# Second attention of a two-layer decoder: unshifted scores in a ring of three banks, one minimum per head, turned minima behind the first scores, VectorE's other work reordered

## What was changed

The pair of score banks becomes a ring of three (head k of slot n lies in bank (4 n + k) mod 3), and the minimum is taken head by head, 512 columns at a time. TensorE waits for the one bank that it needs. To have a bank for that, `psM` (turned rows, projected rows) loses its own and becomes the second half of `psO`, so `values` gains waits for the readers of that half, and the turn of the output's norm goes to `psA`. TensorE's slot begins with the first scores; the turned values and then the turned minima follow. The shifted scores' last matmul comes ahead of the unshifted ones' in each pair. The output projection and the norm behind it move by a batch, with the last ones in a new function `last`. VectorE's minima stand between its other steps in a new order: head 0, shift, head 1, divide, heads 2 and 3, and then the rest; the gathered rows are added two batches ahead, half in slot 2 and half in slot 3. The copy of the projected keys (with its bias) moves from ScalarE to VectorE, and the rounding and its rest are done for queries and keys apart. GpSimd issues three batches of gathers ahead of the first norm, not two, and no longer hands them over: VectorE waits for the DMAs itself.

```diff
-        psS = ph.ps("psS", [P, 2, 512])
+        psS = ph.ps("psS", [P, 3, 512])
-        psM = ph.ps("psM", [P, 512])
+        psM = psO[:, S:2 * S]
...
             def first_scores(b, p, new, lagging):
...
-                        pe.wait_ge(low_done, n * 2)
+                    if n:
+                        pe.wait_ge(low_done, n * 4 - 1)
...
-                            score(psS, c, blk, qk4[rows, p, 0, at], qk4[rows, p, 1, :])
+                            score(psS[:, (4 * n + c) % 3, :], blk, qk4[rows, p, 0, at], qk4[rows, p, 1, :])
...
                 for c in range(2):
+                    if lagging:
+                        near(psZ[:, c, :], 4 * G + 2 + c, z_done)
                     if new:
-                        near(psS, c, 4 * p + c, s_done)
-                    if lagging:
-                        near(psZ, c, 4 * G + 2 + c, z_done)
+                        near(psS[:, (4 * n + c) % 3, :], 4 * p + c, s_done)
...
             def second_scores(b, p, new, lagging):
-                    pe.wait_ge(low_done, n * 2 + 1)
+                    pe.wait_ge(low_done, n * 4 + 1)
...
+                if p == 0 and b >= 2:
+                    pe.wait_ge(y_used, b - 1)
+                if p == 2 and prep:
+                    pe.wait_ge(cur_ready, b + 2)
+                if p == 3 and b:
+                    pe.wait_ge(oc_kept, b)
                 for j in range(BT):
                     for hh in range(4):
                         mm = pe.matmul(psO[hh * VW:(hh + 1) * VW, 0:S], v_aug[:, j, 4 * G + hh, :], probT[:, p % 2, hh, j, :],
...
             def slots(b, new, prep, has_unit):
                 for p in range(4):
-                    if has_unit(p, 1):
-                        turn_lows(b, p)
                     if new or has_unit(p, 2):
                         first_scores(b, p, new, has_unit(p, 2))
+                    turned_free(n)
                     if has_unit(p, 3):
-                        turn_values(b, p, has_unit(p, 1))
+                        turn_values(n)
+                    if has_unit(p, 1):
+                        turn_lows(n)
+                    if p == 0 and b >= 2:
+                        output(b - 2)
+                    if p == 2 and prep:
+                        ln_in.turn(pe, b + 1, psM)
+                    if p == 3 and b:
+                        turn_rows(b - 1)
...
+                    if new and p == 1:
+                        value_rows(b)
                     if prep and p == 2:
                         project(b + 1)
+                    if p == 3 and b >= 2:
+                        ln.turn(pe, b - 2, psA)
                     if has_unit(p, 2):
-                        values(b, p)
+                        values(b, p, prep)
...
-            def keep_qk(b):
+            def keep_q(b):
                 nc.scalar.activation(qk[:, 0, :], psA[:, 0:S], ACT.Identity, bias=bq_scaled[:], scale=-SCALE).then_inc(qk_ready, 1)
-                nc.scalar.activation(qk[:, 1, :], psA[:, S:2 * S], ACT.Identity, bias=g.bqk1[:, 1:2]).then_inc(qk_ready, 1)
...
+            def round_part(b, k):
+                act.wait_ge(qk_ready, b * 2 + 1 + k)
+                nc.scalar.copy(qk_hi[:, k, :], qk[:, k, :]).then_inc(hi_done, 1)
...
-                    dve.wait_ge(gathered, b + 1)
+                    dve.wait_ge(fetched[b % 4], 16 * 2 * BT * (b // 4 + 1))
...
+            def keep_k(b):
+                dve.wait_ge(qk_ready, b * 2 + 1)
+                v.tensor_scalar(qk[:, 1, :], psA[:, S:2 * S], g.bqk1[:, 1:2], None, ALU.add).then_inc(qk_ready, 1)
...
+            def low_of(n, k):
+                dve.wait_ge(s_done, n * 4 + k + 1)
+                v.tensor_reduce(low[:, n % 2, :, :].rearrange("p i (h r) -> p h i r", h=4)[:, k, :, SHIFT],
+                                psS[:, (4 * n + k) % 3, :].rearrange("p (i s) -> p i s", i=BT), AX.X, ALU.min).then_inc(low_done, 1)
...
+                    if prep and p == 3:
+                        split_lo(b + 1, 1)
+                    if new:
+                        low_of(n, 0)
                     if has_unit(p, 1):
                         shift(b, p)
+                    if new:
+                        low_of(n, 1)
+                    if p == 0 and b >= 2:
+                        choice_kept(b - 2)
+                    if has_unit(p, 3):
+                        divide(b, p)
+                    if new:
+                        low_of(n, 2)
+                        low_of(n, 3)
+                    if p == 2 and b >= 2:
+                        ln.apply(dve, b - 2)
+                    if prep and p == 2:
+                        keep_k(b + 1)
+                        split_lo(b + 1, 0)
+                    if b + 2 < B and p >= 2:
+                        add_choice(b + 2, p - 2)
+                    if prep and p == 0:
+                        statistics(b + 1)
+                    if prep and p == 1:
+                        ln_in.apply(dve, b + 1)
...
+                    if p == 1 and b >= 2:
+                        out_statistics(b - 2)
...
             fetch(0)
             fetch(1)
-            hand_over(0)
+            fetch(2)
+            ln_in.rstd(pool, 0)
```

More of the change, by code:

```diff
@@ L1619, in spread_parts, with score, near @@
                 mm.then_inc(spread_done, 1)
[L1621 to L1628, removed]
+            def score(at, blk, left, right):
+                pe.matmul(at[:, blk * S:(blk + 1) * S], left, right, start=(blk == 0), stop=False, skip_group_check=True)
+            def near(at, head, done):
+                blocks = at.rearrange("p (b x) -> p b x", x=P)[:, 0:4:3, :]
+                pe.matmul(blocks, g.distance[:, 0, 0:P], g.slopes[:, head, :].unsqueeze(1).to_broadcast([P, 2, P]),
                           start=False, stop=True, skip_group_check=True).then_inc(done, 1)
@@ L1714, in turn_values, with turn_lows, turn_rows, output @@
                 mm.then_inc(ot_done, 1)
+            def turn_lows(n):
+                pe.wait_ge(low_done, n * 4)
+                for i in range(BT):
+                    mm = pe.transpose(psT[:, i * P:(i + 1) * P], low[:, (n + 1) % 2, i, :], g.ident[:])
+                mm.then_inc(lowt_done, 1)
+            def turn_rows(b):
+                pe.wait_ge(o_norm, b * 4 + 4)
+                for i in range(BT):
+                    mm = pe.transpose(psM[:, i * P:(i + 1) * P], o_rows[:, i, :], g.ident[:])
+                mm.then_inc(oc_done, 1)
+            def output(b):
+                pe.wait_ge(oc_kept, b + 1)
+                for i in range(BT):
+                    mm = pe.matmul(psM[:, i * P:(i + 1) * P], o_cols[:, i * P:(i + 1) * P], g.wo1[:], start=True, stop=True)
+                mm.then_inc(y_done, 1)
+            def value_rows(b):
+                for j in range(BT):
+                    mm = pe.matmul(psA[:, j * P:(j + 1) * P], cur[:, j * P:(j + 1) * P], g.wqkv1[:, 2, :], start=True, stop=True)
+                mm.then_inc(v_done, 1)
             def context_keys():
@@ L2012, in slots, with last @@
-                    if p == 3 and old:
-                        out_statistics(b)
-                    if p == 3 and not new:
-                        ln.apply(dve, b - 1)
+                    if p == 1 and b >= 2:
+                        out_statistics(b - 2)
+            def last():
+                choice_kept(B - 1)
+                out_statistics(B - 1)
+                ln.apply(dve, B - 1)
             rounds_of_four(dve, first, slots)
+            last()
         @block.gpsimd
```

208 lines of the change are left out of this document (79 added, 129 removed).

## What the kernel has to compute

```python
h = layernorm(x)                                   # x already holds the experts' output of layer 0
q, k, v = split(h @ qkv_w.T + qkv_b)               # 16 heads of 8 features
s = (q @ k.T) * 8**-0.5 - 0.5**head * abs(i - j)   # [head, 256 queries, 256 keys]
x = x + softmax(s, axis=-1) @ v @ out_w.T + out_b
```

## The kernel as it stood

| | |
|---|---|
| time, three runs | 1540.22 us median (1539.47 to 1541.39) |
| profiled execution, its own time | 1542.66 us |
| profiled execution, its span | 1540.9 us |
| TensorE busy over the span | 1435.6 us (93%) |
| VectorE, ScalarE, GpSimd busy | 1069.3, 1006.1, 501.3 us |

### Profiler output for the unedited kernel

How to read it: one execution, slowest core, us unless ns; L and a number is a source line. 1 busy time by engine, 2 the same in 40 slices (tenths; PEclk the granted TensorE clock), 3 DMA queues, 4 the chain that set the end, 5 groups by cost and what they waited for, 6 DMA issues and landing times. The chain is left out here.

```text
span 1540.9 us, 36073 instructions
## 1 busy us (share of the span) xinstructions
PE 1435.6 (93%) x11636; PEld 1104.1 (72%) x11683; DVE 1069.3 (69%) x3463; ACT 1006.1 (65%) x2667; POOL 501.3 (33%) x860
## 2 busy tenths in 40 slices
PE   7999999999999977789999979999999978999998
PEld 5777777777777744468999956666666646777797
DVE  6777677777677747566666637888888855774665
ACT  6888788888778726426666656667777755663454
POOL 4333233333333316303333222322333205541133
PEclk9999999999999989688999988999999998997999
DMA  7000000000000031101111210000000000000000
GB/s 222 2 2 2 2 2 2 2 2 1 2 2 2 1 164 35 48 4 45 47 49 46 47 61 15 14 12 14 15 15 15 9 1 1 2 2 0 4 24 28
DMA packets 34011, 37.07 MB, mean 24 GB/s; under 512 B 5440, under 2 KB 29504, under 8 KB 32944
## 3 DMA queue, kind: packets, MB, share of 16 engines
q1 hardware_dynamic: 29520, 26.02, 5.3%
q0 software_dynamic: 4320, 8.86, 2.1%
HBM read 26.01 MB, written 8.85 MB: 23 GB/s over the span
## 5 line engine op out<-in xcount | busy, mean ns | idle before, releaser
L672 POOL TENSOR_SCALAR a_prob<-a_prob,a_inv 128x128 f32<-128x128 f32 (+1 forms) x256 | 126.3, 503 | 331.8 <-DVE a_inv L548 331.8
L475 ACT ACTIVATE a_prob<-a_psS,a_low 128x128 f32<-128x128 f32 (+1 forms) x512 | 208.8, 427 | 0.9 <-DVE a_low L538 0.9
L538 DVE CUSTOM_DVE_ANT_0 a_psS<-a_psS,a_bias 128x128 f32<-128x128 f32 (+1 forms) x512 | 167.5, 388 | 36.4 <-ACT a_prob L475 28.0
L1842 ACT ACTIVATE a_probT<-a_psZ 128x512 f32<-128x512 f32 x256 | 139.0, 595 | 74.1 <-PE a_psZ L1628 74.1
L466 ACT COPY a_probT<-a_psT 128x384 f32<-128x384 f32 x256 | 122.8, 480 | 87.7 <-PE a_psT L369 84.5
L1925 DVE TENSOR_REDUCE a_low<-a_psS 128x4 f32<-128x1024 f32 x128 | 156.2, 1220 | 31.1 <-PE a_psS L1628 28.0
L369 PE MATMUL a_psT<-ident,a_prob 128*128 128x128 f32 x768 | 132.4, 281 | 4.2 <-ACT a_probT L466 1.8
L1364 POOL DMA_INDIRECT ring_rows<-rows_dram,source x71 | 67.0, 943 | 173.6 <-PE e_psX L1451 122.2
L323 PE MATMUL a_psS<-a_qk 64*128 64x128 f32 (+1 forms) x1024 | 119.3, 352 | 1.4 <-ACT a_qk L458 1.4
L369 PEld LDWEIGHTS a_psT<-ident,a_prob 128*128 128x128 f32 x768 | 84.4, 140 | 44.9 <-issue 38.4
L359 PE MATMUL a_psO<-a_probT,a_v 128*64 128x256 f32 (+1 forms) x1024 | 111.5, 339 | 0.0
(11 more groups left out here) (375 smaller groups left out, 4127.0 us busy)
## 6 DMA issues: line engine op xcount, KB each, us to landing
sorted_out<-ctx SPq DMA_DIRECT2D x71, 64.0 KB, 1.6
in_lo<-in_gate_up SPq DMA_DIRECT2D x4, 1024.0 KB, 7.8
x<-in_x SPq DMA_DIRECT2D x8, 256.0 KB, 6.8
down<-in_down SPq DMA_DIRECT2D x1, 2048.0 KB, 14.9
rows_dram<-rows SPq DMA_DIRECT2D x8, 256.0 KB, 2.2
out<-x SPq DMA_DIRECT2D x8, 256.0 KB, 2.3
ring_rows<-rows_dram,source POOLq DMA_INDIRECT x71, 2.6
cw<-in_count_wide SPq DMA_DIRECT2D x1, 1024.0 KB, 4.7
```

Of the source, the lines that this page charges most:

```text
L475: nc.scalar.activation(prob[:, 2 * (p % 4) + k, lo:hi], psS[:, u, lo:hi], ACT.Exp, bias=low[:, u, i:i + 1], scale=-1.0, accum_out=total[:, ...
L538: nc.vector.tensor_tensor_reduce(psS[:, u, lo:hi], psS[:, u, lo:hi], bias0[:, 2 * p + k, lo:hi], 1.0, LEAST, ALU.add, ALU.min, low[:, u, i ...
L672: nc.gpsimd.tensor_scalar(w, w, inv[:, 2 * (q % 2) + 1, i:i + 1], 1.0, ALU.mult, ALU.mult).then_inc(norm_done[1], 1)
L1842: nc.scalar.activation(probT[:, (p + half + 1) % 2, 2 * half + c, :, :].rearrange("p j s -> p (j s)"), psZ[:, c, :], ACT.Exp, scale=-1.0). ...
```

## On the chip

Faster: a run takes 1.7% less time than it did.

The changed kernel takes 1512.37 us (median of 4 runs, 1511.3 to 1517.07), and the kernel before, measured beside it, 1540.07: a ratio of 0.9825 with an interval of 0.9803 to 0.9847. The change makes the kernel 27.7 us faster. Forecast were 16.3 us and 1524; the measured time lies 0.6 us under the lower end of the range.

What follows compares the result with a forecast made beforehand. TensorE and VectorE's ping-pong over one pair of banks was taken as the bound. Batch 20.76 to 19.5 us gains 20.2; start +3.7 and -0.3, end +0.5: -16.3, so 1524 us; forecast bounds 1513 to 1531, 8-in-10 range 1513 to 1541.

Steps and rivals of the forecast that it cites:

- The bound before: Second attention: TensorE and VectorE wait for each other over one pair of score banks, 20.76 us per batch.
- TensorE's queue: TensorE's own steps after the change: 16.52 us in four slots plus 2.56 of extras, 19.1 us per batch.
- minima turned 0.36: TensorE's step turning the minima, once per slot, priced at 0.36 us from the earlier trace.
- the value rows: TensorE's two value-row matmuls, once per batch, taken at 0.28 us, up to 0.55.
- The cut minimum: VectorE's minimum over 512 columns: 0.69 us by row, 0.61 by step; sixteen add 0.56 us per batch.
- Stalls: Second scores wait for VectorE's late shift: 0.4 us in slot 2, 0.1 in slot 3, about 0.5 per batch.
- signs of being wrong: Second scores waiting in all slots, minima 0.7 or more apart, exponentials as last wait before first scores, period above 20.
- The start: Stage start: four more gathers ahead of the norm's power cost 3.7 us, shorter copies return 0.3; bounds 2.5 and 5.5.
- The end: Stage end: one output and norm run after the last slot, 0.5 us more, between 0 and 1.
- (a): Rival: VectorE late in more slots than walked, batch 20.2 us, 1535 us in all; 22 in 100.
- (b): Rival: period unmoved, every removed wait returns at the shift; 1538 to 1543 us; 8 in 100.
- (c): Rival: VectorE becomes the bound with instructions at row durations, batch 21.0 us, 1548 us; 12 in 100.

Runs made afterwards that it cites:

- e2: Changed kernel with a pair of score banks in place of the ring of three, new orders kept: 1544.90 us, 1.0036 of the kernel before.
- e4: Changed kernel with the turned minima back ahead of the first scores and the shift heading VectorE's slot: 1537.20 us, 0.9985 of the kernel before.
- e8: Changed kernel with two gather batches ahead of the first norm's power and all gathered rows added in slot 3: 1504.54 us, 0.9764 of the kernel before.
- e6: Changed kernel with one more VectorE reduction of 128 columns at the end of each slot: 1517.34 us, 0.9858 of the kernel before.
- e3: Kernel before with only the minima turned behind first scores and turned values, and the shift behind the first half's minimum: 1545.68 us, ratio 1.0036.
- e1: Changed kernel with two gather batches, not three, ahead of the first norm's power: 1510.51 us, 0.9789 of the kernel before.

## Afterwards

### Why the prediction came out as it did

**The bound before: confirmed, but for one part.** That the two engines' ping-pong over one pair of banks set the period, and no engine's sum, is what e2 shows: the old banks under the new order bring the waits and the period back. What the prediction did not see is that the turned minima's old place, with the bank shared there, holds the period nearly as long by itself (e4).

**TensorE's queue: the term of the turned minima was mis-sized.** The step "minima turned 0.36" was read from the earlier trace rows, where that pair stands behind a wait for the minimum and ahead of the first scores. Behind the turned values and ahead of the spread it takes 0.22 (1056.35 to 1056.57). That is 4 x 0.14 = 0.56 us per batch, the largest error of the sum. Most of it is not the wait, as another slot of the kernel before shows, where the same pair stands without one:

```profile
1064.68 0.38 PE L1701 MATMUL a_psT<-ident,a_low 128*128 128x128 f32 x2
1064.99 0.38 PE L1623 MATMUL a_psS<-a_qk 32*128 32x256 f32 x1
```

Ahead of the scores, whose matmuls have 32 rows, it takes 0.31 with no wait; the changed kernel's output norm takes the same 0.31 ahead of the values, of 32 columns (1058.58 to 1058.89). Behind a wait but ahead of other matmuls of 128 rows a pair takes 0.27 (e4, 1060.46 to 1060.73). So 0.09 of the 0.14 goes with what follows and 0.05 with the wait. Three smaller errors: the spread takes 0.77, not 0.68 (+0.36 per batch), as its last matmul has a step of 0.21 ahead of the scores and not 0.11; the second scores take 0.88 in three slots, not 0.98 (-0.30), as the values no longer follow them there; the value rows 0.54, not 0.28 (+0.26, at the upper bound given). With the other transposes at 0.22 and 0.31 instead of 0.28, the 19.1 becomes some 18.7; the least steps add up to 18.64.

**VectorE: the step right, the sum somewhat high.** The cut minimum was forecast at 0.69 by row and 0.61 by step, and has 0.685 and 0.60. The steps in the timeline make the cut 16 x 0.60 - 8 x 1.15 = +0.4 per batch. By the Trainium skill (VectorE: DVE Perf Modes, the section on the TRN2 errata), with its 120 cycles from PSUM, sixteen would cost 0.66 each, an estimate of +1.0 per batch; the trace has +0.4, and the measurement decides. The engine is occupied 18.6 us per batch where 19.1 were summed; 0.16 of that is the minima, and the remaining 0.3, by subtraction, would lie in the 18.1 read off the kernel before.

**Stalls: slots and cause right, sizes not, and one left out.** Forecast were 0.5 ahead of the second scores of slots 2 and 3 (0.4 and 0.1); by the sum of steps there are 0.37 in all. The spread-to-scores step is 0.21 in slots 0 and 1, 0.31 in slot 2 and 0.34 in slot 3, so slots 2 and 3 have 0.10 and 0.13. The cause is the one forecast, a late shift: in both slots the second scores begin 0.52 after VectorE's shift does (1057.18 to 1057.70 in slot 3), in slot 1 0.58 and in slot 0 1.01. Slot 2 has less than forecast because VectorE reaches it only 0.47 late, not 0.7 (head 0's minimum starts 1.34 after the first scores and was due at 0.87): TensorE's slot 1 is 0.26 longer by the value rows. e8 shows that the additions stand behind slot 3's stall.

Another 0.07 stands ahead of slot 1's first scores, which wait for ScalarE's exponentials (slot 0's second scores, the exponentials, the values, slot 1's first scores):

```profile
1043.40 0.38 PE L1622 MATMUL a_psS<-a_qk 32*128 32x256 f32 x1
...
1044.22 1.08 ACT L1858 ACTIVATE a_probT<-a_psZ 128x512 f32<-128x512 f32 x2
1044.38 1.07 PE L1694 MATMUL a_psO<-a_probT,a_v_aug 128*32 128x256 f32 x16
1045.45 0.35 PE L1622 MATMUL a_psS<-a_qk 32*128 32x256 f32 x1
```

The exponentials end at 1045.30, 1.90 after the second scores begin, as walked. But the first scores follow 0.15 later, at 2.05, where the prediction had them due at 1.98 and put the hand-over at nothing. Exponentials as the last wait ahead of the first scores were one of its signs of being wrong; they are that in one slot of four. The last 0.07 of the stalls was not located.

**The batch**, then, is 18.64 + 0.37 = 19.01, not 19.5, and the gain over sixteen batches 27.2 us, not 20.2. The period lies below what any rival gave.

**The start: cause right, too small.** Forecast +3.4 to the first scores, measured +4.7. The copy of the first input is 4.1 later (forecast 3.7), and the split's shorter copies give back 0.36 (2.03 us from the query copy to the spread in place of 2.39; forecast 0.3). The rest is the first projection at a lower TensorE clock: from 918 to 925 us the granted clock is 0.51 in the mean, the lower level of 1.2 GHz for nearly all of it, where the kernel before has 0.85 from 915 to 922; this comes after an idle time of 2.72 us, one pair of transposes and 0.54 more; the projection's four matmuls take 2.08 us and not 1.13. The sum had nothing for that, the bound did: 4.7 lies inside the 5.5. The first projection starts at 919.77 where near 921 was named as a sign, in an execution whose gathers start 1.6 us earlier.

**The end: wrong in sign.** +0.5 was taken for the output and norm behind the last slot; the way from the last shift to the next stage is 1.3 us shorter. What shortens it was not tried.

The errors at the two ends nearly cancel (+1.3 and -1.8). The stage gained 23.8 us where 16.3 were forecast, and the miss is that of the batch, most of it in TensorE's steps. The other 3.9 us of the 27.7 lie outside the stage: 1.9 in the two profiles, in unchanged code (the start of the gathers, and the rest behind), and 2 between the profiles and the medians, in executions whose stages no profile shows. As the same code's start varies by 7.2 us over the profiles, I take both for scatter.

**The rivals.** (a), VectorE late in every slot with a period near 20.2, did not occur; e6 shows that 0.7 us more of VectorE's work per batch would have brought 0.4 of it. (b), that the waits return at the shift, is what e3 measures where the bank is missing. (c), VectorE bound at row durations, falls with steps of 0.60.

### What to carry to other kernels

When two engines hand banks back and forth, the end of one wait can leave another as the next in line: here a third bank, or an order that takes the last hand-over off the head of the queue, did not help alone, and together they gave 1.7 us of 20.8. So price them together, and look for a bank that two hand-overs still share. Price a step of a queue from a place with the same instructions around it: the same pair of transposes takes 0.22, 0.27, 0.31 or 0.37 us by what stands ahead of it and behind it. And look at what is placed ahead of the first small instruction of an in-order queue: four gathers there cost 4 to 5 us, which a swap of two lines gave back.

### What was not expected of the hardware

A pair of 128x128 transposes takes a step of 0.22 us ahead of other matmuls of 128 rows and columns and 0.31 ahead of the scores' 32 rows or the values' 32 columns, with the same row of 0.38; a wait or the values ahead of the pair add 0.05 and show in the row (0.41 to 0.44). The last spread matmul shows the same 0.10 ahead of the scores (0.21 against 0.11). What in the change of shape takes that time was not tried. And one and the same code ahead of the stage reached the first gather between 896.5 and 903.7 us over twelve profiles, on all versions alike; why was not tried. That spread of 7.2 us is a quarter of what the change gains, and a single span would have hidden the gathers' cost in e1.
